# A fused attention and expert block: where VectorE adds the odd token tiles' y

## The diff under test

Of the four additions of an image's y, the two of the odd token tiles (the second half's) leave the head of stage 0 of the following iteration. They now stand at the end of stage 3 of the iteration before, behind `second_norm` and in front of the weighting of that stage's expert pair. The image they work on is the same; no other engine's program changes.

```diff
             def body(base, off):
-                n, a, s, z, b, y, y_last = (Img(base, off + d) for d in (5, 4, 3, 2, 1, -1, -2))
+                n, a, s, z, b, y = (Img(base, off + d) for d in (5, 4, 3, 2, 1, -1))
                 for stage in range(STAGES):
                     if stage == 0:
-                        run(output_first, y_last, 1)
-                        run(output_second, y_last, 1)
                         if n.exists():
                             first_sum(n)
...
                         run(probs_by_key, s)
                         run(weights_by_expert, b, Img(base, off))
                         run(second_norm, z)
+                        run(output_first, y, 1)
+                        run(output_second, y, 1)
                     c, pair = second_product(stage, base, off)
                     if c.exists():
                         wait(dve, mm2_done, EPAIRS * c.m + pair + 1)
```

## The program it belongs to

```python
x = x + conv_ref(ln_c(x), Wq, bq, Wk, bk, Wv, bv)   # q, k of 8 channels, v of 64
t = to_tokens(x)                                    # 1024 tokens an image
t = t + ffn_ref(ln_t(t), gate_w, gate_b, W1, b1, W2, b2)

def conv_ref(...):                                  # attention along each row of 32 tokens
    scores = einsum('bhwd,bhvd->bhwv', q, k)
    return einsum('bhwv,bhvc->bhwc', softmax(scores), v)

def ffn_ref(...):                                   # 8 experts, hidden width 128
    probs = softmax(xf @ gate_w + gate_b)
    cw = the two largest probs of each token, 0 for the other experts
    return sum over e of cw[:, e] * (gelu(xf @ W1[e] + b1[e]) @ W2[e] + b2[e])
```

## The kernel as it stood

| what | before |
|---|---|
| time, median of 3 runs | 408.53 us (407.91 to 415.3) |
| the profiled execution's own time | 407.76 us |
| its span, first to last instruction | 406.0 us |
| TensorE matmul (PE) busy | 376.8 us, 93% of the span |
| VectorE (DVE) busy | 306.0 us, 75% |
| ScalarE (ACT) busy | 259.0 us, 64% |
| GpSimd (POOL) busy | 255.2 us, 63% |
| mean granted TensorE clock | 0.992 of full speed |
| chain of work that ended last | PE 52%, DVE 24%, issue 17% |

### Its profile

The page is one execution under the profiler, slowest core; times in us unless marked ns, Lnnn a source line. Parts: engine busy times, 40 slices in busy tenths (PEclk is TensorE's granted clock), DMA queues, the critical chain, the costliest instruction groups (busy, mean ns, idle before and its releaser), DMA issues.

```text
span 406.0 us, 9144 instructions
## 1 busy us (share of the span) xinstructions
PE 376.8 (93%) x3026; PEld 187.5 (46%) x3026; DVE 306.0 (75%) x704; ACT 259.0 (64%) x320; POOL 255.2 (63%) x231
## 2 busy tenths in 40 slices
PE   5897779999999999999999999999999999999982
PEld 5775743444445353534445444535444443433331
DVE  2355759798897979798888979797988677777443
ACT  1434378676876767675778767675767675747540
POOL 7837345867677677767676776777585446363624
PEclk9998999999999999999999999999999999999998
DMA  5990035443709081644628090725446281927552
GB/s 115 169 215 6 2 97 117 109 103 81 157 6 230 7 202 30 144 92 102 134 52 184 3 232 2 178 58 135 103 104 135 63 175 26 212 65 174 124 112 53
DMA packets 43947, 43.71 MB, mean 108 GB/s; under 512 B 31632, under 2 KB 35728, under 8 KB 43920
## 3 DMA queue, kind: packets, MB, share of 16 engines
q1 hardware_dynamic: 42736, 43.06, 47.8%
q10 hardware_dynamic: 1184, 0.30, 0.3%
HBM read 38.62 MB, written 4.72 MB: 107 GB/s over the span
## 4 chain that ended last, share of the span: by engine, by line
PE 52%; DVE 24%; issue 17%; ACT 2%; POOL 2%; DVEq 1%; DMA 1%; POOLq 0%; ACTq 0%
PE ps_h L672 17%; PE ps_y L672 16%; PE za L672 11%; PE zb L672 5%; DVE gy L662 5%; DVE probs_t L573 4%; DVE resid L561 2%; DVE top_all L513 2%; DVE resid L555 2%; PE za L698 1%; DVE resid L594 1%; DVE xn L579 1%; DVE sc_sum L460 1%; DMA resid<-in_x 1%; DVEq L63 1%
## 5 line engine op out<-in xcount | busy, mean ns | idle before, releaser
L369 ACT ACTIVATE h<-ps_h,b_col 128x1024 f32<-128x1024 f32 x128 | 138.2, 1111 | 93.7 <-PE ps_h L672 93.7
L336 POOL TENSOR_TENSOR acc<-acc,gy 128x512 f32<-128x512 f32 x96 | 120.3, 1275 | 59.7 <-DVE gy L662 59.7
L672 PE MATMUL ps_h<-x2t,w_sb 64*128 64x512 f32 x512 | 127.2, 615 | 0.0
L672 PE MATMUL ps_y<-h,w_sb 128*64 128x512 f32 x512 | 123.4, 602 | 1.5 <-DVE gy L662 1.5
L662 DVE SCALAR_TENSOR_TENSOR gy<-ps_y,b_col,cw_all 128x1024 f32<-128x1024 f32 x48 | 61.3, 1278 | 30.2 <-PE ps_y L672 30.2
L672 PEld LDWEIGHTS ps_h<-x2t,w_sb 64*128 64x128 f32 x512 | 44.1, 186 | 71.4 <-issue 65.9
L305 POOL TENSOR_TENSOR rstd<-var,minus_half 128x8 f32<-128x8 f32 x32 | 52.7, 1647 | 32.2 <-DVE var L443 32.0
L298 POOL TENSOR_TENSOR xc<-resid,mean 128x512 f32<-128x512 f32 x32 | 32.8, 1044 | 46.3 <-DVE mean L432 26.3
L672 PEld LDWEIGHTS ps_y<-h,w_sb 128*64 128x64 f32 x512 | 32.1, 136 | 48.0 <-issue 43.9
L672 PE MATMUL ps_h<-ident 128*128 128x128 f32 x178 | 26.6, 308 | 4.3 <-POOL probs_t L289 4.3
L573 DVE STREAM_TRANSPOSE probs_t<-probs 32x256 f32<-32x256 f32 x64 | 27.8, 435 | 1.4 <-POOL probs L323 0.7
(11 more groups left out here) (67 smaller groups left out, 466.1 us busy)
## 6 DMA issues: line engine op xcount, KB each, us to landing
cw_all<-cw_rows SPq DMA_DIRECT2D x128, 256.0 KB, 6.2
out<-resid SPq DMA_DIRECT2D x15, 256.0 KB, 7.1
cw_rows<-cw_t SPq DMA_DIRECT2D x64, 8.0 KB, 1.4
w_sb<-in_L_ffn_W SPq DMA_DIRECT2D x3, 256.0 KB, 5.4
resid<-in_x SPq DMA_DIRECT2D x1, 512.0 KB, 4.8
resid<-in_x SPq DMA_DIRECT2D x1, 256.0 KB, 4.2
resid<-in_x ACTq DMA_DIRECT2D x1, 256.0 KB, 4.6
out<-resid SPq DMA_DIRECT2D x2, 128.0 KB, 2.0
```

The costliest lines, as they stand in the source:

```text
L336: pool.tensor_tensor(acc[c.par][:, at], acc[c.par][:, at], gy[:, pair % 2, at], ALU.add)\
L369: nc.scalar.activation(h[:, slot, :], ps_h[:, slot % 2, :], ACT.Gelu, bias=b1_col[:, e:e + 1])\
L672: return nc.tensor.matmul(*args, start=True, stop=True)
```

## Expected

The prediction took TensorE to bound the steady part: 408.5 us less 6.4 us of removed waits is 402.1, put at 402.5 us for a small loss at images with less room, with a range of 400.9 to 405.8 us.

## Timing with the edit

The edit saved 1.0% of the run time.

| what | before | after |
|---|---|---|
| time, median of 7 runs | 409.43 us (407.91 to 415.3) | 405.99 us (404.17 to 409.98) |
| ratio after to before | | 0.9896, 95% interval 0.9858 to 0.9934 |
| the profiled execution's own time | 407.76 us | 409.98 us |
| its span | 406.0 us | 408.2 us |
| its mean granted TensorE clock | 0.992 | 0.971 |

The account below looks back on a forecast made before the run.

Parts of the forecast that it names:

- TensorE sets the pace: Steady part: TensorE bounds; at an iteration boundary its product with the probabilities starts 0.54 us late, released by VectorE's second addition.
- the wait removed would be kept almost whole: Iteration boundaries: TensorE's wait for the second addition, 6.4 us in 11 waits, goes to zero, nearly all of it gained.
- images with less room: Images where the later weighting leaves less slack: a small part of the gain lost, so 402.5 us instead of 402.1.
- the weighting, 0.84 us later, would leave 0.35 us to the next product into its PSUM tile: After the boundary: weighting ends at about 232.2 us, next product into ps_y issues at about 232.57, unheld in most images.
- VectorE's work behind the weighting would end where it ended before: VectorE's queue after the boundary: the reordering adds no work, so what follows the weighting finishes at its old time.
- The strongest way to the other side: Later weighting delays the ps_y product or, through GpSimd's additions, a later stage by 0.84 us in some 12 images: about 412 us.
- a wait on the bounding engine is worth its length: Over the span: the 6.4 us of removed waits counted in full as TensorE's own time, subtracted from 408.5 us.

## Looking back

### Why the prediction was right, and where it was off

**That TensorE sets the pace and loses about half a microsecond an image to VectorE's second addition: right.** The product with the attention's probabilities was released late because VectorE's weighting of an expert pair (1.27 us) stood ahead of that addition. With both additions ahead of the weighting, this wait fell from 6.4 us in 11 times to nothing. This is the main cause of the 1.0% (405.99 against 409.43 us). That it is the order and not the amount of work at the head of the stage is shown by moving the first addition alone: the weighting then still stands ahead of the second, the waits stay at 0.54 and 0.82 us, and the time does not change (ratio 1.0009, 0.9969 to 1.0049). With GpSimd's last addition of an image cut to 16 of 512 columns and VectorE's order left as it was, nothing changes either (ratio 1.0006), so that addition did not set the pace before.

**That the wait removed would be kept almost whole, 6.4 us, less a small part: too large.** Two profiles of the changed kernel gain 4.0 and 3.8 us in the nine steady images, where 5.3 us of waits were removed. In the drain the second profile kept all of it (1.12 us, the 0.23 and 0.89 us of two waits); the first kept 0.24 us, with TensorE's clock at 0.63 and 0.50 in its last 8 us. About 1.4 us were lost in the steady part. The measured ratio, 0.9896 of 409.43 us, is a gain of 4.3 us, where 6.0 had been forecast. On the time before that the forecast started from (408.53 us) the ratio gives 404.3 us, inside the range of 400.9 to 405.8; the median of after itself, 405.99 us, lies just above it. That the range held most of the loss is owed to its width: the loss was put down to images with less room, and that is not where it came from.

**That the weighting, 0.84 us later, would leave 0.35 us to the next product into its PSUM tile, and that VectorE's work behind the weighting would end where it ended before: this is the step that failed.** In every second image there was no room: that product started 1.17 us behind the one before it instead of 0.92, and such images take 22.16 us against 21.79. I took VectorE's arrival at the weighting from the trace of before, as if the move couldn't change it. It did, by way of GpSimd. The later weighting makes GpSimd's additions later, the last of them now runs over a VectorE step with two SBUF inputs, and this step takes 0.54 to 0.70 us instead of 0.21. It ends 8.87 and 9.07 us in turn after the start of the product with the probabilities, where it was 8.37 in before, and VectorE, which has no listed wait from there to the next weighting, reaches it late. With GpSimd's last addition cut short in the changed kernel the step took 0.22 us, and the steady images 21.79 us, but for one of 21.89. With a fill of scratch memory in its place, about as long but reading nothing, it took 0.21 us, again at 21.79 us an image. Over nine images that is 1.9 us less than in the changed kernel (196.2 against 198.1 us) and 5.9 less than in before (202.1), more than the 5.3 us of waits: a wait of 0.54 us went with an image of 22.40, so it cost some 0.07 us more than it lists.

The Trainium skill, SBUF: State Buffer, section Who interferes with whom, states that a VectorE instruction with two SBUF inputs contends with a GpSimd instruction that reads SBUF, and not with one that only writes it, and that the shared ports are an exclusive lock. By that rule the two runs come out as they did, and the trace agrees in the detail: the held step ended 0.09 us behind GpSimd's addition (200.49 against 200.40 us).

**The strongest way to the other side, a later weighting passed on by GpSimd's additions: the right route, the wrong size.** The prediction priced it at the whole 0.84 us an image and 412 us. It passes on 0.37 us in every second image. VectorE's addition of the attention's output out of PSUM (0.69 us) now runs during GpSimd's addition instead of behind it, at the same 0.69 us, which would pay back part; no run tested this apart.

**That a wait on the bounding engine is worth its length.** This holds only as far as the next loop. With the two additions cut by 0.4 us together in their old place an image gained only about 0.25 us, because VectorE then met GpSimd's addition some 0.4 us before its end: a small step of the gate (L485, 128x64) took 0.74 to 0.81 us instead of 0.34 to 0.43. From the end of the weighting at the boundary to the end of that step it was 8.15 and 8.33 us in turn in before, and 8.15 and 8.32 with the additions cut: a chain through GpSimd that the cut leaves as it was. So, as the timelines have it, the kernel before had two loops of almost the same length, one through TensorE and one through GpSimd. The move shortens the first by the weighting and also re-times the second, in which the same interval becomes 6.71 and 6.81 us while the weighting itself comes later.

**What the prediction left out: TensorE's clock while the pipeline fills.** The changed kernel's first profile had it at 0.50 from 60 to 70 us, and the second norm's transposes of its first steady image came 6.44 us later than in before; the second profile lost 3.14 us there. The changed kernel's executions at a lowered mean clock (0.971 to 0.989, all 11 whose clock is listed) have a median span of 404.2 us. Those of before at such a clock (0.970 to 0.986, 12 of 26) have 409.75 us. Like with like, I estimate the gain from these medians at about 5.5 us; the second profile, outside the fill, gained 4.9 us (3.8 and 1.1). Either is nearer to the forecast, and the clock took part of it back in the medians. Whether the change makes the lowered clock likelier is open. It sets in between 49 and 50 us (a granted clock of 0.86 and 0.57 in that microsecond in the two profiles, 1.00 in before), shortly after a gap from 47 to 48 us in which TensorE did nothing; but before has the same gap and keeps its clock. The first addition of any y in the changed kernel starts at 95.07 and 91.92 us, so no moved instruction has run by then. And two kernels with the same order on VectorE, one with GpSimd's last addition cut short and one with it replaced by the fill, each had a lowered mean clock in two executions of four. But 11 of 11 against 12 of 26 is hardly chance, and no run here shows what else would differ.

### What to carry to other kernels

When an instruction on a helping engine releases the bounding one, ask what stands ahead of it in its queue and is needed later; putting the release first gives back the wait. Moving a part of the work is no use where the long instruction still stands ahead of the one that releases, as with the first addition moved alone here. Then follow what was pushed back: not only who waits for it, but what it will run beside. A VectorE step that GpSimd's reading holds shows no wait here, only a longer duration, so compare the durations of the same instruction in two traces. And judge by the steady pitch of the images as well as by the total, since the fill can differ by more than the change is worth.

### What the runs showed of the hardware that was not expected

- The mean granted clock of one and the same kernel falls into two groups. Before: 0.990 to 0.992 with spans of 405.7 to 407.8 us in 14 executions, 0.970 to 0.986 with 409.1 to 414.5 us in 12. In the profiles of kernels with a lowered mean clock it fell to 0.50 in stretches between 49 and 71 us, while the pipeline filled. Before was profiled only at 0.992 and shows no such stretch.
